# Softmax maximum of a local attention kernel as a tree of elementwise maxima

## The edit

The maximum over 25 maps was four `tensor_reduce` operations, each over 98 pixels, that read the maps with a stride. It becomes nine `tensor_tensor` maxima of one to four whole maps each, with intermediate results in the three value buffers (A, B, C: the ones that the head's first value products will take, in this order). A step waits for the score copies that it reads, no longer for all of them, for TensorE's sums that read the value buffer's earlier content, and for earlier steps. The scheduler's model is changed in the same way, so the orders of TensorE and ScalarE can come out otherwise.

```diff
-MAX_PARTS, SUB_PARTS = 4, KS
+MAX_TREE = [(("A", 0), 4, (5, 1), (15, 1), None), (("B", 0), 2, (10, 1), (13, 1), None),
+            (("B", 2), 2, (9, 3), (19, 1), None), (("A", 0), 4, ("A", 0), ("B", 0), 2),
+            (("C", 0), 4, (1, 1), (21, 1), None), (("A", 0), 4, ("A", 0), ("C", 0), 4),
+            (("A", 0), 2, ("A", 0), ("A", 2), 5), (("A", 0), 1, ("A", 0), ("A", 1), 6),
+            (None, 1, ("A", 0), (0, 1), 7)]
+MAX_PARTS, SUB_PARTS = len(MAX_TREE), KS
...
+def ready_after(step):
+
+    slots = [at + i * by for at, by in step[2:4] if at not in ("A", "B", "C") for i in range(step[1])]
+    return max([u for u, unit in enumerate(UNITS_OF) for slot in slots
+                if slot in (slot_of(*HALF_PLANE[unit[0]]), slot_of(*(-d for d in HALF_PLANE[unit[0]])))], default=0)
...
-    TIMES = {"max": 4.6, "sub": 2.25, "reciprocal": 2.65}
+    TIMES = {"max": 0.1, "sub": 2.25, "reciprocal": 2.65}
...
-            add("dve", ("max", j, m), TIMES["max"], [("copy", j, S_UNITS - 1)])
+            add("dve", ("max", j, m), 0.15 + 0.43 * MAX_TREE[m][1],
+                [("copy", j, ready_after(MAX_TREE[m]))] + [("sum", V_ORDER[V_AT[("value", j, 0, 0)] - 1]) if j and m >= 2 else None])
...
-            def max_part(j, m):
-                if m == 0:
-                    dve.wait_ge(sc_copied, S_UNITS * (j + 1))
-                w = PIX // MAX_PARTS
-                nc.vector.tensor_reduce(smax[:, m * w:(m + 1) * w],
-                                        sc[j % 2][:, :, m * w:(m + 1) * w].rearrange("p k n -> p n k"),
-                                        AX_X, ALU.max).then_inc(lmax_done, 1)
+            def max_step(j, m):
+
+                dst, n, first, second, behind = MAX_TREE[m]
+                before = V_AT[("value", j, 0, 0)]
+                temp = {t: v_tiles[(before + i) % V_RING].rearrange("p (k n) -> p k n", k=CH) for i, t in enumerate("ABC")}
+
+                def operand(x):
+                    return temp[x[0]][:, x[1]:x[1] + n] if x[0] in temp else sc[j % 2][:, x[0]:x[0] + (n - 1) * x[1] + 1:x[1]]
+
+                if first[0] not in temp or second[0] not in temp:
+                    dve.wait_ge(sc_copied, j * S_UNITS + ready_after(MAX_TREE[m]) + 1)
+                if second[0] not in temp and dst and before:
+                    dve.wait_ge(v_summed, before - V_RING + 1 + "ABC".index(dst[0]))
+                if behind is not None:
+                    dve.wait_ge(lmax_done, MAX_PARTS * j + behind + 1)
+                nc.vector.tensor_tensor(operand(dst) if dst else smax.unsqueeze(1), operand(first), operand(second), ALU.max).then_inc(lmax_done, 1)
```

More of the change, by code:

```diff
@@ L1177, in _ @@
                 elif task[0] == "max":
-                    max_part(*task[1:])
+                    max_step(*task[1:])
                 elif task[0] == "sub":
```

## The program it belongs to

```python
def _L1_conv_ref(x, w_out, b_out):
    K2 = KSIZE * KSIZE                                  # 25 shifts
    hdim = D // NHEADS                                  # 8 heads of 8 channels
    patches = extract_patches(x)
    p = patches.reshape(N, NHEADS, hdim, K2, H, W)
    q = x.reshape(N, NHEADS, hdim, 1, H, W)
    scores = (p * q).sum(axis=2, keepdims=True)
    att = jax.nn.softmax(scores, axis=3)                # over the 25 shifts
    out = (p * att).sum(axis=3).reshape(N, D, H, W)
    out = jnp.einsum('ndhw,od->nohw', out, w_out) + b_out[None, :, None, None]
    return out

x = x + _L0_conv_ref(_gn(x), ...)
x = x + _L1_conv_ref(_gn(x), L1_conv_w_out, L1_conv_b_out)
```

## The kernel as it stood

| | before |
|---|---|
| median of 3 runs | 1965.46 us (1964.26 to 1965.99) |
| profiled execution, its own time | 1962.19 us |
| span of the profiled execution | 1960.4 us |
| VectorE (DVE) busy | 1627.2 us, 83% |
| TensorE (PE) busy | 1557.5 us, 79% |
| GpSimd (POOL) busy | 1162.3 us, 59% |
| ScalarE (ACT) busy | 1044.7 us, 53% |
| mean granted TensorE clock | 0.897 |

### Its profile

One profiled execution on the slowest core, in us unless ns is written; L12 is line 12 of the kernel. 1 busy time (PEld: TensorE's weight loads), 2 busy tenths in 40 slices (PEclk: granted clock), 3 DMA queues, 4 the chain that ended last, 5 costly groups with the idle time before them and its releaser, 6 DMA issues.

```text
span 1960.4 us, 53519 instructions
## 1 busy us (share of the span) xinstructions
PE 1557.5 (79%) x21545; PEld 789.1 (40%) x21545; DVE 1627.2 (83%) x2105; ACT 1044.7 (53%) x1927; POOL 1162.3 (59%) x843
## 2 busy tenths in 40 slices
PE   5889999999999999244986949859598595994935
PEld 3667777777777777100221212212122121221413
DVE  5987777777777777479999999899999999999724
ACT  3566677766777666234455554554645545444200
POOL 4434544444545445004869969698796987964800
PEclk9999999999999999675997969969799697996968
DMA  6000000000000000422014140141401404005069
GB/s 266 1 1 33 4 29 33 0 33 0 33 0 33 0 41 14 115 52 52 2 45 112 29 114 16 43 113 28 111 20 43 113 25 113 21 14 223 23 231 401
DMA packets 46596, 126.42 MB, mean 64 GB/s; under 512 B 12644, under 2 KB 24932, under 8 KB 41316
## 3 DMA queue, kind: packets, MB, share of 16 engines
q1 hardware_dynamic: 46436, 124.04, 20.5%
HBM read 79.04 MB, written 38.54 MB: 60 GB/s over the span
## 4 chain that ended last, share of the span: by engine, by line
PE 51%; DVE 28%; issue 10%; ACT 5%; SPq 2%; DMA 1%; DVEq 1%; POOLq 0%; POOL 0%; ACTq 0%
PE PS L1380 11%; PE PS L1267 8%; DVE PS L1140 7%; PE PS L1357 7%; DVE arena L1159 6%; PE PS L1255 6%; PE PS L1343 5%; PE PS L1221 4%; PE PS L1246 3%; DVE consts L1101 3%; DVE arena L1148 2%; PE PS L1400 2%; DVE arena L1053 2%; DVE arena L1134 2%; PE PS L1225 2%
## 5 line engine op out<-in xcount | busy, mean ns | idle before, releaser
L777 POOL TENSOR_TENSOR arena<-arena 128x1856 f32<-128x1856 f32 (+8 forms) x182 | 670.8, 3726 | 237.5 <-ACT arena L911 188.5
L1159 DVE TENSOR_TENSOR arena<-arena,PS 128x1568 f32<-128x1568 f32 x382 | 658.9, 1781 | 26.8 <-PE PS L1380 25.2
L1343 PE MATMUL PS<-arena,consts 128*32 128x285 f32 (+10 forms) x2176 | 252.6, 540 | 197.8 <-POOL arena L777 128.0
L1380 PE MATMUL PS<-arena,consts 32*32 32x392 f32 x12800 | 385.3, 511 | 22.8 <-DVE arena L1159 22.3
L735 POOL TENSOR_TENSOR arena<-arena,consts 128x196 f32<-128x196 f32 x512 | 294.2, 609 | 161.5 <-ACT arena L825 157.0
L953 ACT ACTIVATE PS<-arena 128x392 f32<-128x392 f32 x382 | 190.9, 501 | 344.2 <-DVE arena L1159 342.3
L1267 PE MATMUL PS<-arena 128*128 128x96 f32 x2048 | 265.7, 273 | 3.1 <-ACT arena L838 1.6
L1267 PEld LDWEIGHTS PS<-arena 128*128 128x128 f32 x2048 | 249.9, 192 | 5.3 <-issue 3.5
L1357 PE MATMUL PS<-arena,consts 128*128 128x392 f32 x400 | 193.2, 578 | 52.2 <-DVE arena L1148 52.2
L742 POOL TENSOR_TENSOR arena<-arena 128x392 f32 (+1 forms) x64 | 78.6, 1228 | 255.2 <-DVE arena L1080 255.2
L1343 PEld LDWEIGHTS PS<-arena,consts 128*32 128x32 f32 x2176 | 50.3, 115 | 396.0 <-issue 182.2
(11 more groups left out here) (97 smaller groups left out, 1663.1 us busy)
## 6 DMA issues: line engine op xcount, KB each, us to landing
arena<-x_dram SPq DMA_DIRECT2D x32, 616.0 KB, 7.5
arena<-x_dram SPq DMA_DIRECT2D x240, 77.0 KB, 2.0
arena<-in_x_dram SPq DMA_DIRECT2D x8, 1568.0 KB, 14.7
x_dram<-arena SPq DMA_DIRECT2D x8, 1568.0 KB, 5.2
attn_dram<-arena SPq DMA_DIRECT2D x256, 49.0 KB, 1.9
arena<-x_dram SPq DMA_DIRECT2D x8, 1568.0 KB, 17.6
arena<-attn_dram SPq DMA_DIRECT2D x8, 1568.0 KB, 17.6
out_dram<-arena SPq DMA_DIRECT2D x8, 1568.0 KB, 24.7
```

What stands on the lines that cost most here:

```text
L777: nc.gpsimd.tensor_tensor(tile, x_part, by, ALU.mult).then_inc(pool_tile, 1)
L1159: nc.vector.tensor_tensor(by_channel(v_tiles[n % V_RING]), shifted_values(half, k), over_channels(PS[:, 2 + n % W_BANKS, 0:PIX]), ALU.mult ...
L1343: mm = nc.tensor.matmul(PS[g * GROUP:(g + 1) * GROUP, 0, 0:(hi - lo) * cols], fold, tile[:, (g * rows + lo) * cols:(g * rows + hi) * cols] ...
L1380: mm = nc.tensor.matmul(PS[dst, 4 + i, 0:PIX], ident[src, src], tile[src, c * PIX:(c + 1) * PIX], start=done == 0, stop=done == NK - 1)
```

## Expected

The prediction took GpSimd's loop to bound the six middle heads at 119 us each. Savings of 30 us there, 7 us in the first head and 10 us in the last sum to 47 us: 1918 us, range 1895 to 1950.

## On the chip

The edit cost 0.71% of the run time.

| | before | after |
|---|---|---|
| median | 1964.86 us (1960.39 to 1965.99, four runs beside the changed kernel) | 1977.18 us (1976.37 to 1979.53) |
| ratio, 95% interval | | 1.0071 [1.0056, 1.0086]: 0.7% slower, clear of 1 |
| profiled execution, its own time / its span | 1962.19 / 1960.4 us | 1977.07 / 1975.2 us |
| mean granted TensorE clock | 0.897 | 0.897 |

The prediction was 1918 us, faster. The mean granted clock is the same, so the time is to be looked for in the engines. The first fence is a listing by line and form of VectorE in the local attention stage of the changed kernel (busy us, mean ns of one; then the idle time before them); L1164 is the new maximum. It answers to L1140 in the earlier trace rows.

What follows compares the result with a forecast made beforehand.

Steps and rivals of the forecast that it cites:

- The cost of the tree: Local attention maximum: nine elementwise operations take 11.1 us a head in place of 18.4 us of reductions, VectorE losing 7.3 us.
- The wait for the last score copy: VectorE reaches the maximum 4.6 us before the last score copy; the first four steps, some 5.7 us, fill this.
- The step that failed: Local attention, between heads: the nine maxima move into GpSimd's idle time, where nothing collides, so holding by GpSimd is unlikely.
- the strongest way to the other side: Two-SBUF-input steps and GpSimd's products exclude each other: four steps a head held 3.5 us each; slower had chance 0.09.
- GpSimd's gap: GpSimd's idle time between two heads, 14 to 16 us, while ScalarE normalises the next pixels.
- The slow case of 1985 us: Four steps held 3.5 us each and GpSimd held 11 us: 127 us a head, kernel about 1985 us; slower had chance 0.09.
- The pace of the middle heads: GpSimd's loop sets 119 us in six middle heads: 103 busy, 7 for TensorE, gap about 9; 5 us less each.
- the smaller gap: GpSimd's idle time between heads shrinks from 14 to about 9 us, as ScalarE's normalising stood behind weights for VectorE's last products.
- The first head: The first head's maximum in local attention is exposed, so the cheaper maximum gives 7 us there.
- The last head: The last head in local attention gives 7 us of maximum and its wait, 10 us together.

## Looking back

### Why the prediction was wrong

**Main cause.** VectorE's maxima with both inputs in SBUF and GpSimd's products, which read SBUF, exclude each other, and the maxima ran beside the products. With the second input of the same nine operations read from PSUM, and all sizes, waits and orders kept, the kernel took 1932.1 us instead of 1977.2 us. (It is then no maximum over the 25 maps, and the exponential got a scale of 1/64.) The 45 us are the exclusion; without it the changed kernel would have been 31 us faster than the one before (1963.4 us). A kernel that does compute the maximum, with its running value in PSUM, bears this out: 1920.3 us under the same orders, and no operation held.

**The cost of the tree was right.** The forecast was 11.1 us a head (so 7.3 us less than the reductions, 58 us over eight heads, not 59), from the rate of VectorE's products; the first head, with GpSimd idle, took 11.2 us, and the nine operations with one SBUF input took 88.7 us busy over eight heads (57.1, 22.5, 4.5 and 4.6 us by size). In the changed kernel they took 170.3 us: 81.6 us of VectorE's busy time is waiting for GpSimd, more than the 56 us (144.9 less 88.7) that the tree saves. The trace books it as busy time, with the operation's own duration prolonged until some 0.4 or 0.8 us after the product's end. The wait for the last score copy that the tree was to fill was read in one head, 4.6 us; over all heads it was 24.0 us, 3.0 us each.

**The step that failed.** The prediction named this exclusion as the strongest way to the other side, with four held steps a head, and thought it unlikely, because the tree would move into GpSimd's gap (the time between two heads in which GpSimd waits for normalised pixels), where nothing collides. That step failed. In five of the six middle heads four steps were held, exactly that number, for 11.8 us (it had said 14), and in the first of them six steps for 18.8 us. The gap was no longer at that place: GpSimd's last score product started 2.2 us after the tree, where the old maximum had started 10 us after that product's end, and only three of the nine steps ran in the gap behind it. The prediction took the engines' orders as given. But the change also told the scheduler of a shorter maximum with early steps, and so changed the order of the sums, copies and pixel normalisations; which of these moves brings GpSimd's last product beside the tree was not tried.

Nor does the gap hold the whole tree under the old orders: there the maximum took 16.8 to 21.8 us in the middle heads, not 11.2. The slow case of 1985 us was near the 1977.2 us measured, and its 127 us a head near the 126 to 127 of five of the six middle heads; the mistake is in the chance that it got. One of its terms was off: it had GpSimd held for all 11 us of a tree, and GpSimd's instructions in this stage took 804.6 us in all against 790.8 us without the exclusion, 1.7 us a head.

**What the orders do.** With the tree as it is and TensorE's and ScalarE's orders of the kernel before, it took 1943.0 us: there the tree starts in the gap, 45.5 us (134.2 less 88.7) are held instead of 81.6, and the kernel is 20 us faster than the one before. The new orders cost 34 us with the tree, but 4.6 us (1932.1 against 1927.5) when its second inputs come from PSUM. So their loss is almost wholly the exclusion that they bring about, and the rest of the orders is not the cause. Whether they are better or worse by themselves depends on the maximum: with its running value in PSUM the kernel was 12 us faster under them (1920.3 against 1932.4), and with the old reductions it took 2026.3 us, with 86.2 us of waits for the last score copies where the kernel before had 24.0.

**The pace of the middle heads.** Forecast was 119 us a head, set by GpSimd: 103 us busy, 7 us for TensorE, and a gap that shrinks from 14 to 9 us because VectorE is relieved. Without the exclusion 118 to 120 us were measured under the new orders in five of the six middle heads (126 in the first); one of them had GpSimd busy for 103 us, waiting 8 us for TensorE, and a gap of 7.1 us. But the reason given for the smaller gap did not hold. With the same relief of VectorE under the orders of before the gap stayed at 13.0 to 15.9 us, and under the new orders it was 7.1 us with the exclusion too; the new orders make it small, which the prediction had not counted on. So it is in part luck that the sum came out.

With the exclusion, five of the six middle heads took 126 to 127 us and the first 133.9. GpSimd no longer sets the pace there: in one of them it idled 21 us, 7.1 of them the gap, and VectorE, with 24.6 us of maximum, only 4 us. The 7 us or so between 119 and 126 are less than the 11.8 us held, mostly because VectorE without the hold then waits 5.1 instead of 1.6 us for the last score copy. The first head gave 7.6 us, as forecast (7 us). The last head was to give 10 us, 7 us of the maximum and 3 us of its wait. That wait was only 1.5 us, one step was held for 3.7 us beside a GpSimd product, and its maximum took 16.6 us instead of 17.9.

**The rule of the exclusion.** The Trainium skill, "SBUF — State Buffer", section "Who interferes with whom", states that a VectorE instruction with two SBUF inputs contends with a GpSimd instruction that reads SBUF, that the ports they share are an exclusive lock, and that the order of issue decides which of the two blocks. It also states that a VectorE instruction with at most one SBUF input, outside the modes that use both ports, does not contend. The traces agree: an operation of 392 elements took 2.98 us beside a product that had started before it and 0.57 us without one, and those with one SBUF input kept 0.57 us beside a product. The same section has `tensor_reduce` on trn2 never contending. The trace agrees: the 32 reductions of before, most of them beside products, took 4.53 to 4.65 us each.

### What to carry to other kernels

Before VectorE's work is exchanged for operations that are cheaper by the element, count their SBUF inputs and look at what GpSimd does at that time. Here an operation of 0.6 us took on the rest of a 3 to 4 us product, and with one input in PSUM the hold was gone (an exact maximum built so took 1920.3 us, where the tree took 1977.2). Where a scheduler sets the orders, its model is part of the change: compare where the neighbours' work starts in both traces, and run the new operations under the old orders once, which separates the two.

### What the runs showed of the hardware that was not expected

- The hold is no idle time in the profile: the held VectorE operation is shown busy, 4.68 us for 784 elements where 0.97 us is its own. A mean per form that doesn't fit the sizes (2.86 us for 392 elements, 1.98 us for 1568) is the sign. GpSimd is held too, less: its score products took 681.3 us in all, and 670.3 us with the one-input operations.
- A reduction over 25 maps, which lie 392 elements apart in SBUF, took 1.88 ns per element read (4604 ns for 2450). One over two maps in PSUM took 981 ns for 784 elements and one of single elements from SBUF 977 ns, the same as an elementwise maximum of 784 elements (979 ns), so 1.25 ns an element. 1.88 ns had been expected for all reductions; what makes the first slower was not tried.
